# A graph message-passing layer: first pairs' results stored into the message table, scatter order, atom buffers, weight queue and bias chain

## The chip, the cores and the metric

The kernel runs on one core of one Trainium2 chip. The metric is the device time of one execution in microseconds, taken over several executions of the same program; beside them one execution is profiled, and all rows below come from that one.

## The reference, cut to what matters

There are 100,000 atoms with 128 features each and 25,000 edges. The edges are sorted by `dst`. The layer is called with `src` as the index of the receiving atom (`idx_i`) and `dst` as that of the sending one (`idx_j`): a run of edges gathers rows that lie near each other and adds to rows all over the table.

```python
def ssp(x):
    return jax.nn.softplus(x) - LN2
xa = ssp(x)
g = rbf @ W_k2f
xi = ssp(xa @ W_i + b_i)
xj_feat = ssp(xa @ W_j + b_j)
pxj = g * xj_feat[idx_j]
xj = jax.ops.segment_sum(pxj, idx_i, num_segments=n_atoms)
m = xi + xj
for l in range(3):
    y = ssp(m)
    m = m + (ssp(y @ W_res1[l] + b_res1[l]) @ W_res2[l] + b_res2[l])
m = ssp(m)
x = layernorm(x + (u * x + (m @ W_out + b_out)))
```

All of it is float32.

## The kernel before, in words

**Tiling.** The atoms are cut into 49 pairs of 2,048 atoms; a pair is two halves `q` of 1,024 and four units of 512 (`PAIR`, `GROUP`, `HALF`, lines 48 to 56). The edges are cut into 49 groups of 512 (`EG`, `EGROUPS`, lines 60 to 65).

**Two stages.** The first stage computes `xi` for every atom and the message of every edge; the second adds the two, runs the residual layers, the output product and the layer norm. Between them lies a barrier made of semaphores: an edge group can add to any row of the message table, so no row is final before the last group has been added.

**Stage 1** is written out in 51 steps (`edges`, line 245; `step` in each engine's block). In step g the four units of pair g are loaded (`load_x`, two buffers `x_nat`), transposed by TensorE, put through exp and ln on ScalarE, multiplied by `W_i`, put through exp and ln again and stored as `xi` to `atom_layer_results` (`store_xi`, line 302, from two buffers `z`). The same step runs edge group g through the `W_j` product, group g-1 through the edge attributes, and group g-2 through a product with the 0/1 matrix `same`, which sums the messages of one receiver within the group (line 997); VectorE copies the sums to one of `HELD` = 20 buffers `comb` (line 759).

**GpSimd's queue in stage 1** (lines 439 to 443) is a fixed order: the gather of group g (four indirect loads of 128 rows, line 419), and from g = `AHEAD` = 38 on the scatter of group g-38 behind it (four indirect stores that add to the table `message_sums`, line 434). A gather from group 24 on waits until TensorE has consumed the group that used its buffer 24 groups earlier (line 416). A scatter waits for its sums, the first also for the whole table to be filled (line 428), and each one for the scatter before it to have landed (line 431), since two additions to one row must not overlap.

**The table** has 101,376 rows and is filled with -ln 2 by 36 stores on ScalarE's DMA queue, three per step (lines 588 and 589), out of one tile of 128 x 2,816 numbers.

**SyncE's queue** (lines 252 to 386) first loads indices, two halves of x, edge attributes and the 13 weight and bias tensors, then stores the receivers' indices to `source_rows` (line 320), waits for that, and from then on works step by step: the next x, the stores of `xi`, the next attributes and the next 512 receivers, broadcast from one row of `source_rows` to all 128 partitions (`load_srow`, line 266). TensorE's first instructions are the transposes of the indices (line 915), a wait for all 13 weights (line 918), two products for the row biases (line 920) and a wait for VectorE's row biases (line 922); the transposes of x come after.

**After stage 1** VectorE and TensorE run a chain of seven small products that make the biases of the residual layers (lines 783 to 804 and 1011 to 1019). SyncE then waits for all scatters (line 345), loads the first rows of the table, and GpSimd adds `xi` to them (`add_sums`, line 460).

**Stage 2** is a loop over the 49 pairs. Per pair ScalarE does 28 exponentials and 28 logarithms of 128 x 512 numbers (lines 619 and 627), TensorE the products, VectorE the softplus' last step (line 825), the sum with x and the norm's statistics, and GpSimd `add_sums` for the next pair, the two passes over x (lines 449 and 456) and the normalisation (line 485).

Of the kernel before, what the change touches and what calls it, by code (L numbers as in the profile page):

```python
# [33 lines left out]
def gnn_kernel(nc, x, src, dst, edge_attr, w_k2f, w_i, b_i, w_j, b_j, w_res1, b_res1, w_res2, b_res2,  # L34
# [40 lines left out]
    xi_dram = nc.dram_tensor("atom_layer_results", (PAIRS * PAIR, F), fp32, kind="Internal").ap()  # L75
    acc_chunks = acc.rearrange("(p r) f -> p (r f)", p=128)
    src_rows = nc.dram_tensor("source_rows", (EGROUPS, EG), fp32, kind="Internal").ap()

    ctx = ExitStack()
    with ctx:  # L80
# [39 lines left out]
        xe_own = sb("xe_own", [128, 10, ET * F])  # L120
# [8 lines left out]
        same = sb("same", [128, 2, ET, EG])  # L129
# [5 lines left out]
        x_nat = sb("x_nat", [128, 2, TILES, F])  # L135
        xj_nat = sb("xj_nat", [128, 2, TILES, F])
        xi_nat = sb("xi_nat", [128, 2, TILES, F])
        z = sb("z", [128, 2, TILES, F])
# [14 lines left out]
        xe = [xe_own[:, i, :] for i in range(10)]  # L153
# [7 lines left out]

        s_w = sem("weights_loaded")
        s_idx = sem("indices_loaded")
# [6 lines left out]
        s_bv = sem("bias_chain")  # L170
        s_rowb = sem("row_biases_ready")
# [37 lines left out]
        s_sp = [sem("xi_stored_A"), sem("xi_stored_B")]  # L209
# [24 lines left out]
        NW = 13 * 16  # L234
# [15 lines left out]

        @block.sync
        def _(sp):

            full = (EGROUPS - 1) * EG
            sp.wait_ge(s_pad, 1)
# [10 lines left out]
            def load_srow(g):  # L266
                sp.dma_start(srow[:, g % 2, :], src_rows[g:g + 1, :].to_broadcast((128, EG))).then_inc(s_la[g % 2], 16)
# [5 lines left out]
            load_x(0, 0)  # L273
            load_x(0, 1)
            load_attr(0)
            load_attr(1)

            sp.dma_start(wi[:, :], w_i).then_inc(s_w, 16)
            sp.dma_start(wj[:, :], w_j).then_inc(s_w, 16)
            sp.dma_start(wo[:, :], w_out).then_inc(s_w, 16)  # L280
            sp.dma_start(wk[0:K, 0, :], w_k2f).then_inc(s_w, 16)
            sp.dma_start(wk[K:2 * K, 1, :], w_k2f).then_inc(s_w, 16)
            sp.dma_start(w1[:, :, :], w_res1.rearrange("l k f -> k l f")).then_inc(s_w, 16)
            sp.dma_start(w2[:, :, :], w_res2.rearrange("l k f -> k l f")).then_inc(s_w, 16)
            with nc.allow_non_contiguous_dma(reason="bias columns, once"):
                sp.dma_start(braw[:, 0:NRES], b_res1.rearrange("l f -> f l")).then_inc(s_w, 16)
                sp.dma_start(braw[:, NRES:2 * NRES], b_res2.rearrange("l f -> f l")).then_inc(s_w, 16)
            for c, b in enumerate((b_i, b_j, b_out)):
                sp.dma_start(brow[:, c, :], b.rearrange("(o f) -> o f", o=1).to_broadcast((128, F))).then_inc(s_w, 16)
            sp.dma_start(u1[:, :], u.rearrange("(o f) -> o f", o=1).to_broadcast((128, F))).then_inc(s_w, 16)  # L290
# [6 lines left out]
            def load_xi(i, q):  # L297

                sp.dma_start(xi_nat[:, q, :, :], xi_dram[bass.ds(i * PAIR + q * GROUP, GROUP), :]
                             .rearrange("(p j) f -> p j f", j=TILES)).then_inc(s_xi[q], 16)  # L300
# [19 lines left out]
            sp.dma_start(src_rows, irow_f[0:EGROUPS, 1, :, :].rearrange("g j p -> g (j p)")).then_inc(s_scr, 16)  # L320
# [4 lines left out]
            for g in range(1, EGROUPS):  # L325
                next_x(g, 0)
                if g >= 2:
                    store_xi(g - 2, 1)
                next_x(g, 1)
                store_xi(g - 1, 0)  # L330
                if g >= 2:
                    next_edges(g)
# [5 lines left out]

            for q in range(2):
                sp.wait_ge(s_X, UNITS * PAIRS)  # L340
                load_x(0, q)
                sp.wait_ge(s_sp[q], 16 * PAIRS)
                sp.wait_ge(s_xT, EGROUPS)
                load_xi(0, q)
# [9 lines left out]
            def pair(i, base, base_next, base_before):  # L354

                for q in range(2):
# [3 lines left out]
                    load_xi(i + 1, q)  # L360
# [9 lines left out]
            pair(0, 0, PAIR, None)  # L370
            with sp.Fori(1, PAIRS - 2) as i:
                pair(i, i * PAIR, (i + 1) * PAIR, (i - 1) * PAIR)
            pair(PAIRS - 2, (PAIRS - 2) * PAIR, LAST, (PAIRS - 3) * PAIR)
# [16 lines left out]
        def _(pool):  # L390
            nc.gpsimd.memset(irow[:, 0, :], 0)
            nc.gpsimd.memset(wk[:, :, :], 0.0)
            nc.gpsimd.memset(irow[:, 1, :], N).then_inc(s_pad, 1)
            nc.gpsimd.memset(ident[:, :], 0.0).then_inc(s_const, 1)
            nc.gpsimd.memset(start_rows[:, :], -LN2).then_inc(s_start, 1)
            nc.gpsimd.memset(brows[:, :, :, :], 0.0)
            nc.gpsimd.memset(ones[:, :], 1.0)
            nc.gpsimd.memset(negln2[:, :], -LN2)
            nc.gpsimd.memset(minus_half[:, :], -0.5)
            nc.gpsimd.memset(minus_one[:, :], -1.0)  # L400
            nc.gpsimd.memset(eps_row[:, :], EPS)
            nc.gpsimd.memset(mask[:, :], 1.0).then_inc(s_const, 1)
            nc.gpsimd.iota(dump_i[:, :, :], pattern=[[128, ET], [0, 64]], base=DUMP, channel_multiplier=1)
            pool.wait_ge(s_const, 1)
            nc.gpsimd.affine_select(out=ident[:, :], in_=ident[:, :], compare_op=ALU.not_equal, fill=1.0, base=0,
                                    pattern=[[-1, 128]], channel_multiplier=1)
# [5 lines left out]
            def gather(g):  # L412

                slot = g % GATHERED
                if g >= GATHERED:
                    pool.wait_ge(s_xT, g - GATHERED + 1)
                    pool.sem_inc(s_pass, 1)
                for j in range(ET):
                    nc.gpsimd.indirect_dma_start(
                        out=xe[slot][:, j * F:(j + 1) * F], out_offset=None, in_=x,  # L420
                        in_offset=bass.IndirectOffsetOnAxis(ap=dst_i[:, j, g:g + 1], axis=0)
                    ).then_inc(s_ga[slot], 16)

            def scatter(c):

                slot = c % HELD
                if c == 0:
                    pool.wait_ge(s_filled, 16 * CCHUNKS)
                pool.wait_ge(s_comb, c + 1)
# [678 lines left out]
```

## Time and profile before

| | us |
|---|---|
| median of 3 runs | 2378.94 |
| the runs | 2371.01, 2378.94, 2379.3 |
| the profiled execution | 2372.11 |
| its span, first to last instruction | 2370.4 |

Over the span ScalarE is busy for 2015.6 us (85%), TensorE 1992.9 us (84%), GpSimd 1752.8 us (74%), VectorE 1717.2 us (72%). Four views are read below: the span in 40 slices, in which each digit is a tenth of busy time; the busy time of each engine by stretches; the instructions of one engine in order of time, with the idle time ahead of an instruction and what ended it in brackets; and the DMA queues of a stretch. Queue q1 is SyncE's, q10 ScalarE's, q0 GpSimd's.

### The profile page before, as it was taken

The numbers are of one execution on the slowest core, as the hardware profiler recorded it, in microseconds if no ns is written. First come the engines' busy times: TensorE is split into PE (matmuls) and PEld (weight loads), VectorE is DVE, ScalarE is ACT, GpSimd is POOL, SyncE is SP. The second block draws the span as 40 slices with busy tenths as digits, with TensorE's granted clock in tenths as the row PEclk, the third lists the DMA queues.
The fourth block names the chain that finished last, engine by engine and source line by source line (L and its number), as shares of the span: only waits on it lengthen the run. The fifth ranks groups of instructions, "written<-read, shape, count | busy, mean of one in ns | idle before, by whom it ended". The sixth has DMA issues, their size and how long they took to land.

```text
span 2370.4 us, 38198 instructions
## 1 busy us (share of the span) xinstructions
PE 1992.9 (84%) x9191; PEld 1215.3 (51%) x9191; DVE 1717.2 (72%) x4299; ACT 2015.6 (85%) x3726; POOL 1752.8 (74%) x1881
## 2 busy tenths in 40 slices
PE   4676999999930089999999999999999999999996
PEld 3566999999920034444444444444444444444443
DVE  3455899999920068778787788888877887778886
ACT  3455999999910089999999999999999999999996
POOL 7762487565556658888888888888888888888886
PEclk9888999999965599999999999999999999999998
DMA  8999899999942323333333333333333333333331
GB/s 296 399 392 390 288 263 272 248 255 248 246 89 26 28 107 142 142 142 142 134 129 126 126 140 133 142 134 140 142 142 142 142 129 125 127 131 134 141 141 63
DMA packets 141465, 407.38 MB, mean 172 GB/s; under 512 B 18828, under 2 KB 51960, under 8 KB 136777
## 3 DMA queue, kind: packets, MB, share of 16 engines
q1 hardware_dynamic: 101704, 328.79, 38.4%
q0 software_dynamic: 34496, 25.72, 7.6%
q10 hardware_dynamic: 5184, 51.91, 5.4%
q8 instruction: 38, 0.62, 0.1%
q14 instruction: 43, 0.34, 0.0%
HBM read 238.73 MB, written 167.61 MB: 171 GB/s over the span
## 4 chain that ended last, share of the span: by engine, by line
ACT 50%; issue 13%; ACTq 1%; POOL 1%; DVE 0%; PE 0%; POOLq 0%; DVEq 0%
ACT e L619 28%; ACT t L627 22%; ACTq L617 1%; POOL message_sums L434 0%; POOL z L485 0%; ACTq L631 0%; POOL xj_nat L464 0%; POOL rstd L474 0%; DVE stats L859 0%; DVE z L850 0%; PE ps L1053 0%; PE ps L1030 0%; DVE uf L825 0%; DVE mv L868 0%; POOLq L80 0%
## 5 line engine op out<-in xcount | busy, mean ns | idle before, releaser
L1044 PE MATMUL ps<-ug,w 128*128 128x512 f32 x2352 | 1154.2, 614 | 93.1 <-DVE ug L825 93.0
L825 DVE SCALAR_TENSOR_TENSOR ug<-t,ps 128x512 f32<-128x512 f32 x1176 | 767.2, 686 | 366.0 <-ACT t L627 342.7
L619 ACT ACTIVATE e<-ps 128x512 f32<-128x512 f32 x1372 | 778.7, 633 | 157.4 <-PE ps L1030 157.4
L627 ACT ACTIVATE t<-e,expb 128x512 f32<-128x512 f32 x1176 | 815.9, 768 | 3.2
L1044 PEld LDWEIGHTS ps<-ug,w 128*128 128x128 f32 x2352 | 394.3, 188 | 783.1 <-DVE ug L825 641.6
L434 POOL DMA_INDIRECT message_sums<-comb,rows x196 | 310.5, 1584 | 184.9 <-issue 183.4
L464 POOL TENSOR_TENSOR xj_nat<-xj_nat,xi_nat 128x1024 f32<-128x1024 f32 x98 | 231.9, 2367 | 238.0 <-DMA xi_nat<-atom_layer_results 232.9
L485 POOL TENSOR_SCALAR z<-z,rstd,shift 128x128 f32<-128x128 f32 x784 | 338.8, 452 | 21.3 <-POOL shift L480 21.3
L1030 PE MATMUL ps<-ident,xj_nat 128*128 128x128 f32 x784 | 121.8, 279 | 167.2 <-POOL xj_nat L464 157.1
L449 POOL TENSOR_TENSOR x_nat<-x_nat,u 128x1024 f32<-128x1024 f32 x98 | 229.8, 2367 | 5.3 <-DMA x_nat<-in_x_dram 5.3
L719 DVE SCALAR_TENSOR_TENSOR z<-t,ps 128x512 f32<-128x512 f32 x196 | 134.4, 686 | 135.2 <-DMA atom_layer_results<-z 67.9
L456 POOL TENSOR_TENSOR x_nat<-x_nat,brow 128x1024 f32<-128x1024 f32 x98 | 230.9, 2381 | 0.0
L550 ACT ACTIVATE e<-ps 128x512 f32<-128x512 f32 x196 | 117.9, 602 | 126.4 <-PE ps L929 126.2
L929 PEld LDWEIGHTS ps<-wi,ug 128*128 128x128 f32 x1568 | 216.5, 200 | 8.5
L929 PE MATMUL ps<-wi,ug 128*128 128x128 f32 x1568 | 216.9, 284 | 0.0
L1053 PE MATMUL ps<-wo,uf 128*128 128x128 f32 x1568 | 206.9, 275 | 0.4 <-DVE uf L825 0.2
L1053 PEld LDWEIGHTS ps<-wo,uf 128*128 128x128 f32 x1568 | 194.1, 192 | 24.3 <-issue 12.7
L1030 PEld LDWEIGHTS ps<-ident,xj_nat 128*128 128x128 f32 x784 | 91.0, 143 | 207.8 <-issue 157.3
L825 DVE SCALAR_TENSOR_TENSOR uf<-t,ps 128x512 f32<-128x512 f32 x196 | 127.1, 688 | 87.9 <-ACT t L627 87.9
L941 PE MATMUL ps<-ident,x_nat 128*128 128x128 f32 x784 | 124.7, 284 | 70.3 <-DMA x_nat<-in_x_dram 65.6
L859 DVE BATCH_NORM_STATS2 stats<-z 128x6 f32<-128x128 f32 x784 | 169.3, 279 | 0.0
L474 POOL TENSOR_TENSOR rstd<-veps,minus_half 128x8 f32<-128x8 f32 x98 | 160.9, 1642 | 7.7
(105 smaller groups left out, 2279.2 us busy)
## 6 DMA issues: line engine op xcount, KB each, us to landing
x_nat<-in_x_dram SPq DMA_DIRECT2D x196, 512.0 KB, 5.8
message_sums<-start_rows ACTq DMA_DIRECT2D x36, 1408.0 KB
atom_layer_results<-z SPq DMA_DIRECT2D x98, 512.0 KB, 4.6
xi_nat<-atom_layer_results SPq DMA_DIRECT2D x98, 512.0 KB, 4.7
xj_nat<-message_sums SPq DMA_DIRECT2D x98, 512.0 KB, 3.4
out_dram<-z SPq DMA_DIRECT2D x98, 512.0 KB, 2.6
srow<-source_rows SPq DMA_DIRECT2D x49, 256.0 KB
attr<-in_edge_attr_dram SPq DMA_DIRECT2D x48, 128.0 KB
```

The costliest lines, as they stand in the source:

```text
L434: nc.gpsimd.indirect_dma_start(out=acc, out_offset=bass.IndirectOffsetOnAxis(ap=rows[:, slot, j:j + 1], axis=0), in_=comb[:, slot, j * F:( ...
L449: nc.gpsimd.tensor_tensor(out=x_nat[:, q, :, :], in0=x_nat[:, q, :, :], in1=u1[:, :].unsqueeze(1).to_broadcast((128, TILES, F)), op=ALU.mu ...
L456: nc.gpsimd.tensor_tensor(out=x_nat[:, q, :, :], in0=x_nat[:, q, :, :], in1=brow[:, 2, :].unsqueeze(1).to_broadcast((128, TILES, F)), op=A ...
L464: nc.gpsimd.tensor_tensor(out=xj_nat[:, q, :, :], in0=xj_nat[:, q, :, :], in1=xi_nat[:, q, :, :], op=ALU.add).then_inc(s_add, 1)
L485: last = nc.gpsimd.tensor_scalar(z[:, q, j, :], z[:, q, j, :], rstd[:, q, j:j + 1], shift[:, q, j:j + 1], ALU.mult, ALU.add)
L619: nc.scalar.activation(e[:, q, h * HALF:(h + 1) * HALF], ps[:, bank(s, q) + h, :], ACT.Exp, **kw).then_inc(s_exp, 1)
L627: nc.scalar.activation(t[:, q, h * HALF:(h + 1) * HALF], e[:, q, h * HALF:(h + 1) * HALF], ACT.Ln, bias=one).then_inc(s_log, 1)
L825: nc.vector.scalar_tensor_tensor(out=target[:, q, half], in0=t[:, q, half], scalar=CAP, in1=ps[:, lo + h, :], op0=ALU.min, op1=ALU.max).th ...
L929: last = nc.tensor.matmul(o[:, j * F:(j + 1) * F], tiles[:, j * 128:(j + 1) * 128], w, start=False, stop=True, skip_group_check=True)
L1030: last = nc.tensor.matmul(ps[:, bank(2, q) + h, j * 128:(j + 1) * 128], xj_nat[:, q, 4 * h + j, :], ident[:, :], is_transpose=True, start= ...
L1044: nc.tensor.matmul(ps[:, lo + h, :], w, ug[:, q, h * HALF:(h + 1) * HALF], start=bool(s % 2), stop=True, skip_group_check=not s % 2).then_ ...
L1053: last = nc.tensor.matmul(ps[:, 4 * q + 2 + h, j * F:(j + 1) * F], uf[:, q, c * 128:(c + 1) * 128], wo[:, :], start=True, stop=True)
```

## The change

1. The first ten pairs (`DIRECT` = 10) store `xi` straight into `message_sums`; the remaining rows of the table are filled with zero instead of -ln 2, in 40 stores of 1,024 KB, one per unit and so four per step. In stage 2 these ten pairs load only the table; the load of `xi` and `add_sums` are left out. The missing -ln 2 is made up for by the constant 2 in the first logarithm and by the start of the bias chain.
2. GpSimd's order: the gathers of 32 groups, then per scatter two of the four gathers of a group. 22 gather buffers instead of 24, 16 buffers of sums instead of 20. The first scatter also waits for the stores of the first ten pairs.
3. Four buffers for x and four for the results of stage 1 instead of two each; x is loaded two pairs ahead.
4. The weights and biases are loaded on ScalarE's queue; TensorE waits for four of them before the row biases, for the rest later, and transposes the first x and the indices ahead of it.
5. The bias chain is cut into seven links in steps 3 to 10, in a bank that the edge sums use too.
6. `source_rows` holds 16 copies of each row, and the broadcast reads all of them.

```diff
-    GATHERED = 24
-    HELD = 20
-    AHEAD = 38
+    GATHERED = 22
+    HELD = 16
+    AHEAD = 32
+    COPIES = 16
...
-    CROWS = 22
-    CCHUNKS = -(-(DUMP + EG) // (128 * CROWS))
-    ACC_ROWS = 128 * CROWS * CCHUNKS
+    DIRECT = 10
+    LEAD = 3
+    CROWS = 16
+    CCHUNKS = -(-(DUMP + EG - DIRECT * PAIR) // (128 * CROWS))
+    ACC_ROWS = DIRECT * PAIR + 128 * CROWS * CCHUNKS
...
             def store_xi(i, q):
                 sp.wait_ge(s_PU, UNITS * i + 2 * q + 2)
-                sp.dma_start(xi_dram[bass.ds(i * PAIR + q * GROUP, GROUP), :]
-                             .rearrange("(p j) f -> p j f", j=TILES), z[:, q, :, :]).then_inc(s_sp[q], 16)
-
-            def next_x(i, q):
-
-                sp.wait_ge(s_X, UNITS * (i - 1) + 2 * q + 2)
-                load_x(i * PAIR if i < PAIRS - 1 else LAST, q)
+                rows_of = acc if i < DIRECT else xi_dram
+                lo = (i if i < DIRECT else i - DIRECT) * PAIR + q * GROUP
+                sp.dma_start(rows_of[lo:lo + GROUP, :].rearrange("(p j) f -> p j f", j=TILES),
+                             z[:, 2 * (i % 2) + q, :, :]).then_inc(s_sp[2 * (i % 2) + q], 16)
+
+            def next_x(g, q):
+
+                sp.wait_ge(s_X, UNITS * (g - 2) + 2 * q + 2)
+                first_x(g, q)
...
             sp.wait_ge(s_cdve, 1)
-            sp.dma_start(src_rows, irow_f[0:EGROUPS, 1, :, :].rearrange("g j p -> g (j p)")).then_inc(s_scr, 16)
+            sp.dma_start(src_rows, irow_f[0:EGROUPS, 1, :, :].rearrange("g j p -> g (j p)").unsqueeze(1)
+                         .to_broadcast((EGROUPS, COPIES, EG))).then_inc(s_scr, 16)
             sp.wait_ge(s_scr, 16)
...
                 if c == 0:
                     pool.wait_ge(s_filled, 16 * CCHUNKS)
+                    for k in range(4):
+                        pool.wait_ge(s_sp[k], 16 * DIRECT // 2)
                 pool.wait_ge(s_comb, c + 1)
                 if c > 0:
                     pool.wait_ge(s_sc, 16 * ET * c)
...
-            for g in range(EGROUPS + AHEAD):
-                if g < EGROUPS:
-                    gather(g)
-                if g >= AHEAD:
-                    scatter(g - AHEAD)
+
+            for n in range(ET * AHEAD):
+                gather(n)
+            for c in range(EGROUPS):
+                for n in range(ET * AHEAD + 2 * c, min(ET * AHEAD + 2 * c + 2, ET * EGROUPS)):
+                    gather(n)
+                scatter(c)
...
-            def pair(i, last=False):
-                if not last:
+            def pair(i, direct=False, last=False):
+                if not last and not direct:
                     for q in range(2):
                         add_sums(i + 1, q)
...
+            act.dma_start(wi[:, :], w_i).then_inc(s_wa, 16)
+            act.dma_start(wj[:, :], w_j).then_inc(s_wa, 16)
+            for c, b in enumerate((b_i, b_j)):
+                act.dma_start(brow[:, c, :], b.rearrange("(o f) -> o f", o=1).to_broadcast((128, F))).then_inc(s_wa, 16)
...
-                    if u < 3 and 3 * g + u < CCHUNKS:
-                        fill_table(3 * g + u)
+                    if UNITS * g + u < CCHUNKS:
+                        fill_table(UNITS * g + u)
...
-                one = expb[:, s - 2:s - 1] if s > 2 and short else 1.0
+                one = 2.0 if s == 2 else expb[:, s - 2:s - 1] if short else 1.0
...
             def step(g, front, mid, back):
                 p = g % 2
+                if 0 <= g - 1 - LEAD < LINKS:
+                    bias_link(g - 1 - LEAD)
...
-            pe.wait_ge(s_w, NW)
...
+            pe.wait_ge(s_ident, 2)
             atoms0(0, 0)
+            pe.wait_ge(s_cdve, 1)
...
+            pe.wait_ge(s_wa, NWA)
+            pe.wait_ge(s_const, 1)
             nc.tensor.matmul(ps[:, 7, 128:256], negln2[:, :], wi[:, :], start=True, stop=True)
...
             def sums(i, q, h, direct):
...
+                if direct:
+                    pe.wait_ge(s_xj[q], 16 * (i + 1))
+                else:
+                    pe.wait_ge(s_add, 2 * (i - DIRECT) + q + 1)
```

## Rows read from the trace of the kernel before

**Rows 1.** The page: the span in 40 slices of 59.3 us, tenths busy.
```profile
ACT  3455999999910089999999999999999999999996
POOL 7762487565556658888888888888888888888886
```

**Rows 2.** Busy us (instructions) of each engine by stretch; then clock, DMA share, GB/s.
```profile
40.00:240.00 200.00, 138.04 (x912) 129.24 (x911) 100.48 (x231) 107.55 (x205) 111.72 (x117) 0.84 0.99 394
260.00:640.00 380.00, 380.00 (x3138) 370.07 (x3136) 345.99 (x793) 354.45 (x691) 242.45 (x170) 1.00 0.94 256
680.00:820.00 140.00, 0.00 (x0) 0.00 (x0) 0.00 (x0) 0.00 (x0) 86.99 (x56) 0.50 0.31 27
840.00:2349.00 1509.00, 1405.43 (x4672) 652.37 (x4672) 1207.91 (x3099) 1503.99 (x2739) 1225.33 (x1443) 1.00 0.36 133
```

**Rows 3.** GpSimd in order of time: start, us, line, what, idle before; gathers and scatters.
```profile
275.09 1.35 POOL L419 DMA_INDIRECT xi_nat<-in_x_dram,dst_i  x1 [5.94 <-PE ps L969]
...
280.48 1.64 POOL L434 DMA_INDIRECT message_sums<-comb,rows  x1 [0.30 <-issue]
...
291.01 0.94 POOL L419 DMA_INDIRECT xi_nat<-in_x_dram,dst_i  x1 [0.30 <-issue]
...
411.92 1.62 POOL L434 DMA_INDIRECT message_sums<-comb,rows  x1 [0.57 <-issue]
...
423.64 1.55 POOL L434 DMA_INDIRECT message_sums<-comb,rows  x1 [4.51 <-issue]
...
648.70 1.55 POOL L434 DMA_INDIRECT message_sums<-comb,rows  x1 [3.87 <-issue]
...
682.36 1.55 POOL L434 DMA_INDIRECT message_sums<-comb,rows  x1 [2.64 <-issue]
...
820.38 1.55 POOL L434 DMA_INDIRECT message_sums<-comb,rows  x1 [2.46 <-issue]
```

**Rows 4.** All engines in order of time, from the last scatter to stage 2.
```profile
829.23 8.11 SPq L294 DMA_DIRECT2D xj_nat<-message_sums  x3
832.56 4.64 POOL L464 TENSOR_TENSOR xj_nat<-xj_nat,xi_nat 128x1024 f32<-128x1024 f32 x2 [5.06 <-DMA xj_nat<-message_sums]
835.05 1.94 PE L1030 MATMUL ps<-ident,xj_nat 128*128 128x128 f32 x8 [156.84 <-POOL xj_nat L464]
```

**Rows 5.** DMA queues from 40 to 240 us: packets, MB, share of the engines' time.
```profile
q10 hardware_dynamic: 4495, 45.01, 55.1%
q1 hardware_dynamic: 8836, 25.63, 33.0%
q0 software_dynamic: 3892, 7.96, 10.9%
```

**Rows 6.** The page's DMA issues: count, KB each, us to landing where known.
```profile
x_nat<-in_x_dram SPq DMA_DIRECT2D x196, 512.0 KB, 5.8
message_sums<-start_rows ACTq DMA_DIRECT2D x36, 1408.0 KB
...
srow<-source_rows SPq DMA_DIRECT2D x49, 256.0 KB
```

**Rows 7.** All engines in order of time, the first 30 us.
```profile
15.64 0.33 SPq L320 DMA_DIRECT2D source_rows<-irow_f  x1
21.07 0.80 SPq L267 DMA_DIRECT2D srow<-source_rows  x2
...
21.30 0.80 PE L920 MATMUL ps<-wi,negln 128*128 128x128 f32 x2 [12.21 <-DMA u<-in_L_gnn_u_dram]
...
26.67 1.97 PE L941 MATMUL ps<-ident,x_nat 128*128 128x128 f32 x8 [4.15 <-DVE irow_f L706]
```

**Rows 8.** DMA queues from 517 to 518 us, while a broadcast of receivers lands.
```profile
q1 hardware_dynamic: 61, 0.13, 114.6%
```

**Rows 9.** TensorE in order of time: the transposes of gathered edge group 12.
```profile
251.14 0.60 PE L969 MATMUL ps<-ident,xj_nat 128*128 128x128 f32 x4
```

**Rows 10.** All engines in order of time: VectorE's last copy of sums.
```profile
669.62 0.69 DVE L759 COPY comb<-ps 128x512 f32<-128x512 f32 x1 [4.22 <-DMA message_sums<-comb,rows]
```

More of the change, by code:

```diff
@@ L150, in gnn_kernel @@
         shift = sb("shift", [128, 2, TILES])
-        xe = [xe_own[:, i, :] for i in range(10)]
+        xe = [xe_own[:, i, :] for i in range(8)]
         xe += [n[:, q, 4 * h:4 * h + 4, :].rearrange("p j f -> p (j f)")
@@ L160, in gnn_kernel @@
         ps = ctx.enter_context(nc.psum_tensor("ps", [128, 8, 512], fp32))
+        s_wa = sem("first_weights_loaded")
         s_w = sem("weights_loaded")
+        s_ident = sem("identity_made")
+        s_link = sem("bias_link_read")
+        s_xl = [sem(f"x_loaded_{i}") for i in range(4)]
         s_idx = sem("indices_loaded")
@@ L208, in gnn_kernel @@
         s_PU = sem("xi_ready")
-        s_sp = [sem("xi_stored_A"), sem("xi_stored_B")]
+        s_sp = [sem(f"xi_stored_{i}") for i in range(4)]
         s_x = [sem("x_loaded_A"), sem("x_loaded_B")]
@@ L248, in edges, with same_block @@
                 step(g, g < EGROUPS, 1 <= g <= EGROUPS, g >= 2)
+        LINKS = 2 * NRES + 1
+        def same_block(p, j, first, end):
+            o = 128 * (j * (j + 1) // 2)
+            return same[:, p, o + first * 128:o + end * 128]
         @block.sync
@@ L325, in _ @@
             for g in range(1, EGROUPS):
[L326 to L329, printed above, removed]
+                for q in range(2):
+                    if g + 1 < PAIRS:
+                        next_x(g + 1, q)
+                    if q == 0 and g >= 2:
+                        store_xi(g - 2, 1)
                 store_xi(g - 1, 0)
@@ L401, in _ @@
             nc.gpsimd.memset(eps_row[:, :], EPS)
+            nc.gpsimd.iota(dump_i[:, :, :], pattern=[[128, ET], [0, 64]], base=DUMP, channel_multiplier=1)
             nc.gpsimd.memset(mask[:, :], 1.0).then_inc(s_const, 1)
[L403 to L406, printed above, removed]
             pool.wait_ge(s_const, 2)
@@ L410, in _, with gather @@
             pool.wait_ge(s_cdve, 2)
-            def gather(g):
+            def gather(n):
+                g, j = n // ET, n % ET
                 slot = g % GATHERED
-                if g >= GATHERED:
+                if g >= GATHERED and j == 0:
                     pool.wait_ge(s_xT, g - GATHERED + 1)
                     pool.sem_inc(s_pass, 1)
[L418 to L422, printed above, removed]
+                nc.gpsimd.indirect_dma_start(
+                    out=xe[slot][:, j * F:(j + 1) * F], out_offset=None, in_=x,
+                    in_offset=bass.IndirectOffsetOnAxis(ap=dst_i[:, j, g:g + 1], axis=0)
+                ).then_inc(s_ga[slot], 16)
             def scatter(c):
@@ L428, in scatter @@
                     pool.wait_ge(s_filled, 16 * CCHUNKS)
+                    for k in range(4):
+                        pool.wait_ge(s_sp[k], 16 * DIRECT // 2)
                 pool.wait_ge(s_comb, c + 1)
@@ L508, in pair @@
                     add_bias(i, q)
-            with pool.Fori(1, PAIRS - 1) as i:
+            with pool.Fori(1, DIRECT - 1) as i:
+                pair(i, direct=True)
+            with pool.Fori(DIRECT - 1, PAIRS - 1) as i:
                 pair(i)
@@ L1078, in _ @@
                     layer(0, s, q)
-            with pe.Fori(1, PAIRS) as i:
-                pair(i)
+            with pe.Fori(1, DIRECT) as i:
+                pair(i, True)
+            with pe.Fori(DIRECT, PAIRS) as i:
+                pair(i, False)
             for q in range(2):
```

265 lines of the change are left out of this document (146 added, 119 removed).

## Prediction

> **What bounds the kernel now.** I read the 40 slices first. ScalarE's row has a hole behind the tenth slice in which GpSimd works on [rows 1], so the kernel is two stages with something between. The stretches then give each part its limit [rows 2]. From 40 to 240 us the DMA engines are busy 0.99 of the time at 394 GB/s and every compute engine is well under full: stage 1 waits for bytes. From 260 to 640 us TensorE is busy all of the time at full clock (2.4 GHz). From 680 to 820 us no compute engine but GpSimd runs. From 840 to 2349 us ScalarE is busy 1504 of 1509 us, and its work there is a fixed count of exponentials and logarithms.
>
> The hole is read in GpSimd's queue [rows 3]. The first scatter goes out at 280.48, behind the gather of group 38 that waited 5.94 us for TensorE to free its buffer; the last group starts at 820.38. Between them lie 48 intervals, of three kinds. Scatters 0 to 10, with a whole gather group ahead of each: (411.92 - 280.48) / 10 = 13.14 us. Scatters 11 to 31, in stage 1 without gathers: (648.70 - 423.64) / 20 = 11.25. Scatters 34 to 48, nothing else running: (820.38 - 682.36) / 14 = 9.86. A group's four issues take 4 x 1.55 + 3 x 0.30 = 7.1 us; the rest is the wait until the scatter before has landed: about 4.1 us beside stage 1, 2.7 in the quiet. Behind the last one come the load of the table, `add_sums` and the first product of stage 2 at 835.05 [rows 4]. So what sets the end is: start of the first scatter, 48 periods, hand-over, 1510 us of ScalarE, tail. Stage 1 itself ends about 670 [rows 10], 150 us before the chain that started in it.
>
> **The change, part by part.** I work out when the first scatter starts, then the periods.
>
> *Start of the first scatter.* It will wait for the fill, for ten pairs' stores and, through half a gather group, for step 10. The fill shrinks from 36 x 1,408 KB = 51.9 MB [rows 6] to 40 x 1,024 KB = 41.9 MB. A step moves four halves of 512 KB, 256 KB of receivers and 128 KB of attributes (512 edges x 64 numbers): 2.49 MB; a gather 128 rows of 512 B, 64 KB. Check on before: by step 12 at 251 us [rows 9], 51.9 + 12.5 x 2.49 + 145 gathers x 0.0655 + 1.2 for weights and indices = 94 MB, at 394 GB/s 238 us, so 13 us were lost at the head. After, by step 10: 41.9 + 11 x 2.49 + 1.05 (x one pair ahead) + 130 x 0.0655 + 1.2 + 1.6 (sixteen copies of the receivers) = 81.7 MB, 207 us.
>
> The head: TensorE now waits 12.21 us for the last of thirteen weights and makes the first transposes of x at 26.67 [rows 7]. Afterwards it needs four tensors from a queue of their own, ScalarE's, which has nothing else to do before the first x. I take 5 us of the 13 as still lost (between 0 and 13). ScalarE issues nine more loads ahead of its first fill; the fill chunks are queued behind them, and after those the exponentials, but x has yet to be transposed. That gives 212 us, and 213 for the store of pair 9, which is issued in step 10. Bounds: 200 us, if the head is full and the sixteen copies make the broadcasts cheap; 245, if x, now asked for two pairs ahead, takes bandwidth that the fill had. For the first: 61 packets of a broadcast take 1.146 us of 16 engines, 0.30 us for 2 KB, while the fill moves its 10 KB packets in 0.39 us [rows 5, 8], so a step spends about 2.4 us of all engines on receivers and could spend under 1. For the second: q10 got 55% and q1 33% while both were asking [rows 5]; smaller fill packets shift that a little towards x. I take 213, near the total of bytes, because the engines were never idle.
>
> On the sixteen copies the Trainium skill speaks against the change. "DMA: Bandwidth & Descriptors", section "Why a DMA increments its semaphore by 16 and not by 1", says that a transfer runs on the largest number of engines up to 16 that divides its outermost count; for 49 rows that is 7. The small store takes 5.4 us from issue to the load that waits for it [rows 7]; no run here shows its engines. By that rule 1.6 MB would hold SyncE's queue for some 9 us more (an estimate by 7/16 of 394 GB/s), against 4 us at the full rate; the sum stays, since the first two pairs' x are issued ahead of it.
>
> *The periods.* A gather costs GpSimd 0.94 + 0.30 = 1.25 us [rows 3], two 2.5 us, less than the 4.1 us wait that stands behind each scatter in stage 1. So they lie beside the wait, and the period stays near 11.25; I take 11.6, as their rows go through the same queue and make the landing a little later. If that cover is gone they cost up to 2.5 us each time. Bounds: 9.86 + 0.2 = 10.1 (the quiet period with 2.5 us in place of the 2.7 us wait) and 13.8 (two gathers added in full); four gathers in their place gave 13.14. 17 groups remain, so 34 scatters carry two gathers.
>
> Chain: 213 + 34 x 11.6 = 607 us. Stage 1: from step 12 to its last copy took 669.6 - 251.1 = 418.5 us [rows 9, 10]; with step 10 at 205 and 11 us a step, step 12 is at 227 and the end at 645. By then (645 - 607) / 11.25 = 3.4 more scatters are out; the remaining 10.6 x 9.86 = 105 us. The last group starts at 750 in place of 820.4: **-70.4 us**.
>
> *Hand-over.* The first ten pairs need no `add_sums`: 4.64 / 2 = 2.3 us between load and first product [rows 4]: **-2.3**.
>
> *Nothing:* the load of `xi` and the 20 `add_sums` of the first ten pairs beyond that, since ScalarE is full in stage 2 whatever GpSimd does [rows 2]; the constant in the logarithm; the bias chain, which lay beside the scatters after 670 and now lies in steps 3 to 10, where all engines wait for bytes. Each link makes TensorE wait for VectorE once more before the sums of a step, with the transposes of that step queued behind; about 1 us each in eight steps (between 0 and 2), inside steps of 19 us. Sixteen buffers of sums: VectorE waits 4.22 us for a scatter at the end today [rows 10]. After, sum 48 needs scatter 32, landed at 213 + 33 x 11.6 = 596, and is made at about 645. 22 gather buffers: the last gathers go out at 213 + 33 x 11.6 = 596 and step 48 comes at 227 + 36 x 11 = 623. Both hold by some 30 to 50 us; and a stall of stage 1 up to 100 us would still end under the scatters.
>
> Sum: 2372.1 - 70.4 - 2.3 = **2299 us**, against the profiled execution, which lies 6.8 us under the median; the runs of before differ by 8 us, so I leave it there.
>
> **The rivals.**
>
> *Fast scatters.* With cheaper broadcasts and no fill the landing falls to the quiet 2.7 us, and two gathers cover it: 213 + 34 x 10.1 + 14 x 9.86 = 694, 2372 - 126 - 2 = 2244. Against it: q0 shares the engines with x and stores at a DMA share of 0.94 all through [rows 2]. The Trainium skill, same page, section "Anatomy of one DMA", puts the fixed cost of such a transfer at about 2.0 us, nearly all of it the write's receipt; by that rule this would be the likeliest case. The trace agrees in the quiet only: 2.7 us there, 4.1 beside stage 1 [rows 3].
>
> *Gathers that don't hide, or a late fill.* With 13.14: 213 + 447 + 138 = 798, 2347. With the fill at 245 and 11.6: 777, 2326.
>
> *No gain.* The gathers add in full, 13.8: 213 + 469 + 138 = 820, 2370. Then the new order has only moved the gathers into the chain and the change doesn't do what it says.
>
> *Slower.* The loads two pairs ahead keep q1 always asking, and the fill, on which all scatters wait, falls behind; stage 1 then runs ahead, which nobody needs. It decides when the first scatter starts later than 213 + 73 = 286 us, that is when the fill gets under 41.9 MB / 280 us = 150 GB/s. At a third of the bandwidth, 131 GB/s, it lands at 325, and with 23 scatters at 11.6 and 25 at 10.0 the last starts at 842: 2372 + 22 - 2 = 2392. Against it: with every queue asking, q10 had 225 GB/s [rows 5].
>
> **How the numbers follow.** Forecast (2265 to 2325 of its own) 0.64; fast scatters 0.12; gathers half hidden or late fill 0.14; no gain 0.06; slower 0.04. The range, 2255 to 2345, leaves out the extreme of the fast case, no gain and slower. About 0.5% is what a measurement of this kernel can tell from no change: faster 0.90, same 0.06, slower 0.04.
>
> **What would show it.** Right: a first scatter near 213, an idle time of 1 to 2 us between second gather and scatter, the hole in ScalarE's row near 100 us wide, stage 2 at 1510 us. Wrong: a fill that lands after 245; waits of 0.3 us ahead of each scatter (gathers too long) or periods near 10; a stage 2 that changes by more than 5 us; a wait of VectorE on scatters well before the end.

## The result and the profile after

The changed kernel takes 2294.45 us (median of four, 2287.44 to 2304.06) beside 2379.12 us for the kernel before (2371.01 to 2381.32): a ratio of 0.9653, with a 95% interval of 0.9604 to 0.9701. Forecast were 2299 us. The profiled execution took 2288.6 us, its span 2286.9 us, 83.5 us less than before's 2370.4; the forecast had 72.7.

The slices of the page, ScalarE and GpSimd, answer to [rows 1]:

```profile
ACT  3556999999910899999999999999999999999995
POOL 7763777777666366677888888888888888788886
```

The hole in ScalarE's row is still there and narrower. By stretches (busy time and instructions of TensorE, its weight loads, VectorE, ScalarE, GpSimd; then clock, DMA share, GB/s), beside [rows 2]:

```profile
40.00:200.00 160.00, 101.97 (x730) 98.31 (x743) 84.20 (x205) 82.17 (x160) 102.20 (x107) 0.81 1.02 402
...
260.00:600.00 340.00, 337.59 (x2759) 331.06 (x2805) 309.15 (x709) 317.12 (x618) 260.69 (x184) 1.00 0.97 264
```

The fill phase is again at the DMA engines' rate, 402 GB/s, but over by 210 us instead of 250. After it TensorE is full at the higher clock, with the DMA engines at 0.97. The width of the hole is ScalarE's idle time ahead of the first exponential of stage 2; two groups of before (first fence) and of after (second), from the end of stage 1 to the last logarithm:

```profile
L627 ACT ACTIVATE t<-e,expb 128x512 f32<-128x512 f32 x1176 | 815.9, 768 | 3.2
L619 ACT ACTIVATE e<-ps 128x512 f32<-128x512 f32 x1372 | 778.7, 633 | 157.4 <-PE ps L1030 157.4
```

```profile
L663 ACT ACTIVATE t<-e,expb 128x512 f32<-128x512 f32 x1176 | 815.9, 768 | 3.2
L655 ACT ACTIVATE e<-ps 128x512 f32<-128x512 f32 x1372 | 778.9, 633 | 110.2 <-PE ps L1091 110.2
```

From 157 to 110 us. Before has 17.87 us more of it, ahead of a small exponential of the bias chain at 679.06, which in the changed kernel lies in stage 1; and ScalarE's stage 1 ends some 20 us earlier (640.5 against 661.2). The busy sums and means are the same to a fifth of a microsecond, so stage 2's work on ScalarE did not change. GpSimd's queue of after, in order of time, beside [rows 3]: the first two scatters with the two gathers between them, scatter 34 (the first without gathers) and the last group.

```profile
217.94 1.63 POOL L455 DMA_INDIRECT message_sums<-comb,rows  x1 [5.13 <-issue]
...
223.59 1.54 POOL L455 DMA_INDIRECT message_sums<-comb,rows  x1 [0.30 <-issue]
225.43 1.02 POOL L438 DMA_INDIRECT xj_nat<-in_x_dram,dst_i  x1 [0.30 <-issue]
226.76 0.98 POOL L438 DMA_INDIRECT xj_nat<-in_x_dram,dst_i  x1 [0.30 <-issue]
228.69 1.63 POOL L455 DMA_INDIRECT message_sums<-comb,rows  x1 [0.96 <-issue]
...
594.59 1.55 POOL L455 DMA_INDIRECT message_sums<-comb,rows  x1 [3.64 <-issue]
...
737.00 1.55 POOL L455 DMA_INDIRECT message_sums<-comb,rows  x1 [3.30 <-issue]
```

The chain starts 62.5 us earlier than before's 280.48 and its last group 83.4 us earlier. The 34 periods with two gathers take (594.59 - 217.94) / 34 = 11.08 us each, and ahead of nearly every one of these scatters about 1 us of idle time is left behind the second gather (median 0.99, in 4 of 33 it is 0.3): the gathers lie inside the wait. Behind the last group the load of the table leads straight to TensorE, as [rows 4] show it for before with `add_sums` between:

```profile
746.09 7.25 SPq L307 DMA_DIRECT2D xj_nat<-message_sums  x4
...
749.58 3.40 PE L1091 MATMUL ps<-ident,xj_nat 128*128 128x128 f32 x16 [102.44 <-DMA xj_nat<-message_sums]
```

From the last group's first issue to TensorE: 14.7 us before, 12.6 after. Stage 1 ended at 647, 22 us earlier than before, with 100 us to go to stage 2.

One thing at the head was not foreseen in its size. SyncE's queue in order of time, the store of the sixteen copies and the first load that waits for it (first fence, beside [rows 7]), and TensorE's wait for that load (second):

```profile
10.40 0.95 SPq L335 DMA_DIRECT2D source_rows<-irow_f  x1
...
36.68 2.17 SPq L281 DMA_DIRECT2D srow<-source_rows  x2
```

```profile
46.62 0.69 PE L1015 MATMUL ps<-ident,attr 128*128 128x128 f32 x2 [10.32 <-DMA srow<-source_rows]
```

The queue stands for 26.3 us, where the small store held it for 5.4 and the prediction's estimate comes to about 14. TensorE stands for 10.32 us for the receivers.

### The profile page after: what moved, and what is told of

It is laid out like the page before. It is cut to its first block, busy times and chain, and to the rows that moved or that the text cites. A ratio compares the mean times of both kernels' runs of the same rounds, so it can differ in the third digit from the quotient of the medians.

```text
span 2286.9 us, 38141 instructions
## 1 busy us (share of the span) xinstructions
PE 1969.3 (86%) x9118; PEld 1201.0 (53%) x9191; DVE 1716.4 (75%) x4298; ACT 2013.3 (88%) x3726; POOL 1712.0 (75%) x1861
## 4 chain that ended last, share of the span: by engine, by line
ACT 52%; issue 14%; ACTq 1%; POOL 1%; DMA 0%; DVE 0%; PE 0%; POOLq 0%; DVEq 0%; SPq 0%
ACT e L655 29%; ACT t L663 22%; ACTq L653 1%; POOL message_sums L455 0%; POOL z L508 0%; ACTq L667 0%; DMA message_sums<-comb,rows 0%; DMA xj_nat<-message_sums 0%; POOL rstd L497 0%; DVE stats L908 0%; DVE z L899 0%; PE ps L1114 0%; PE ps L1091 0%; DVE uf L874 0%; DVE mv L917 0%
## 5 line engine op out<-in xcount | busy, mean ns | idle before, releaser
L455 POOL DMA_INDIRECT message_sums<-comb,rows x196 | 315.3, 1609 | 129.6 <-issue 127.1
L487 POOL TENSOR_TENSOR xj_nat<-xj_nat,xi_nat 128x1024 f32<-128x1024 f32 x78 | 184.7, 2367 | 179.9 <-DMA xi_nat<-atom_layer_results 179.9
L472 POOL TENSOR_TENSOR x_ring<-x_ring,u 128x1024 f32<-128x1024 f32 x98 | 230.3, 2377 | 104.0 <-DMA x_ring<-in_x_dram 103.9
L479 POOL TENSOR_TENSOR x_ring<-x_ring,brow 128x1024 f32<-128x1024 f32 x98 | 231.0, 2392 | 0.0
L965 PEld LDWEIGHTS ps<-wi,ug 128*128 128x128 f32 x1568 | 209.9, 195 | 8.0
L965 PE MATMUL ps<-wi,ug 128*128 128x128 f32 x1568 | 210.1, 278 | 3.3 <-issue 0.4
L899 DVE TENSOR_TENSOR z<-ps,x_ring 128x512 f32<-128x512 f32 x196 | 134.7, 688 | 8.0 <-issue 1.1
```

Source lines behind the costliest of these rows:

```text
L455: nc.gpsimd.indirect_dma_start(out=acc, out_offset=bass.IndirectOffsetOnAxis(ap=rows[:, slot, j:j + 1], axis=0), in_=comb[:, slot, j * F:( ...
L472: nc.gpsimd.tensor_tensor(out=x_nat[:, q, :, :], in0=x_nat[:, q, :, :], in1=u1[:, :].unsqueeze(1).to_broadcast((128, TILES, F)), op=ALU.mu ...
L479: nc.gpsimd.tensor_tensor(out=x_nat[:, q, :, :], in0=x_nat[:, q, :, :], in1=brow[:, 2, :].unsqueeze(1).to_broadcast((128, TILES, F)), op=A ...
L487: nc.gpsimd.tensor_tensor(out=xj_nat[:, q, :, :], in0=xj_nat[:, q, :, :], in1=xi_nat[:, q, :, :], op=ALU.add).then_inc(s_add, 1)
L965: last = nc.tensor.matmul(o[:, j * F:(j + 1) * F], tiles[:, j * 128:(j + 1) * 128], w, start=False, stop=True, skip_group_check=True)
```

## The experiments

"Kernel" below is the changed kernel unless it says before; "first scatter", "period" (mean of the first 34) and "last group" are read from GpSimd's queue as above, in the one execution of each kernel that was profiled. Two series of the kernel itself gave medians of 2294.45 and 2291.9 us, with executions from 2287 to 2304, so in the time alone a difference under some ten microseconds is not told from none. Its first scatter lies between 217.9 and 221.8 us in the four traces that leave the head and the order as they are.

**One copy of the receivers.**

```diff
-    COPIES = 16
+    COPIES = 1
```

> The changed kernel with one copy of the receivers in place of sixteen. Theory (bytes set the first scatter): a broadcast again takes about 2.4 us of all DMA engines a step in place of about 1, ten steps make 14 us more before the table is full; against that the head gets some 5 us back, because SyncE's queue is held for about 5 us by the small store and not for 26. First scatter at 222 to 228 in place of 218, periods near 11.3, time 2302 to 2310. Rival (the sixteen copies cost more than they bring): first scatter at 205 to 212, periods as before at 11.1, time 2282 to 2289.

2299.94 us (2290.96 to 2302.45), 0.9673 (0.9651 to 0.9694). GpSimd's queue of this kernel in order of time:

```profile
211.84 1.63 POOL L455 DMA_INDIRECT message_sums<-comb,rows  x1 [10.38 <-DMA atom_layer_results<-z]
...
609.55 1.55 POOL L455 DMA_INDIRECT message_sums<-comb,rows  x1 [4.60 <-issue]
...
750.37 1.55 POOL L455 DMA_INDIRECT message_sums<-comb,rows  x1 [3.27 <-issue]
```

Neither story holds as a whole. The first scatter comes where the rival put it, 6 us earlier and not later: the fill did not miss the cheaper broadcasts, and the head, freed from the store (10.74 to 16.24), gained. But the periods are 11.70 us in place of 11.08; the other traces with sixteen copies and two gathers, as far as they leave x and the fill alone, have 11.03 to 11.13. The sixteen copies pay later, in the wait for the landing ahead of each scatter: 34 x 0.6 = 21 us for 6 us at the head. Counted from the packet records of the traces (start, size and duration of each packet), a 2 KB packet of the broadcasts takes 0.136 us on average from 260 to 600 us with one copy, 0.101 with sixteen. This is read from one trace of the kernel with one copy: its profiled execution is 13.9 us longer, its median 5.5, and the executions overlap.

**Four gathers per scatter.**

```diff
-                for n in range(ET * AHEAD + 2 * c, min(ET * AHEAD + 2 * c + 2, ET * EGROUPS)):
+                for n in range(ET * AHEAD + 4 * c, min(ET * AHEAD + 4 * c + 4, ET * EGROUPS)):
```

> The changed kernel with four gathers per scatter (17 scatters carry a whole group) in place of two (34 scatters carry half a group). Theory (two gathers fit into the wait for the landing, four do not): 17 periods of 13.1 in place of 11.1, about +34 us, less some 4 because three scatters move into the quiet; last scatter starts near 767, time 2324. Rival (a gather costs GpSimd's queue its issue time wherever it stands, 68 of them in either order): no difference, 2294.

2322.25 us (2320.43 to 2323.19), 0.9778 (0.9761 to 0.9794). GpSimd's queue: the first scatters of groups 1, 18, 35 and the last.

```profile
222.64 1.64 POOL L455 DMA_INDIRECT message_sums<-comb,rows  x1 [8.94 <-issue]
...
439.47 1.56 POOL L455 DMA_INDIRECT message_sums<-comb,rows  x1 [3.46 <-issue]
...
632.10 1.56 POOL L455 DMA_INDIRECT message_sums<-comb,rows  x1 [2.60 <-issue]
...
774.23 1.56 POOL L455 DMA_INDIRECT message_sums<-comb,rows  x1 [2.61 <-issue]
```

That is 17 periods of 12.75 us with four gathers, and behind them 17 of (632.10 - 439.47) / 17 = 11.33 us with none, beside the same stage 1. So two gathers, at 11.08, add nothing to the period of a scatter without gathers, and four add 1.4 us. The time has the theory's size, within 2 us; the last group stands 7 us later than it said. The same 68 gathers cost 28 us more in the median when they stand four to a wait that has room for about three (an estimate: a wait of 4.1 us, 1.3 us a gather).

**The saved bytes put back.**

```diff
-                act.dma_start(acc_chunks[:, c * CROWS * F:(c + 1) * CROWS * F], start_rows[:, :]).then_inc(s_filled, 16)
+                where, k = (acc_chunks, c) if c < CCHUNKS else (spare, c - CCHUNKS)
+                act.dma_start(where[:, k * CROWS * F:(k + 1) * CROWS * F], start_rows[:, :]).then_inc(s_filled, 16)
...
-                    if UNITS * g + u < CCHUNKS:
+                    if UNITS * g + u < CCHUNKS + EXTRA:
...
-                    pool.wait_ge(s_filled, 16 * CCHUNKS)
+                    pool.wait_ge(s_filled, 16 * (CCHUNKS + EXTRA))
```

> The changed kernel with ten more stores of 1,024 KB on ScalarE's queue, into rows that nobody reads, and the first scatter waiting for them too: the bytes that the stored pairs save are put back. Theory (the chain that starts with the table's fill sets the end): first scatter 26 to 34 us later, at 244 to 252, and the time longer by the same, 2320 to 2328. Rival (the chain has slack, stage 1 or the hand-over sets the end): 2294 to 2300.

2324.8 us (2318.88 to 2331.22), 0.9791 (0.9767 to 0.9816). GpSimd's queue, first and last group:

```profile
251.04 1.63 POOL L457 DMA_INDIRECT message_sums<-comb,rows  x1 [38.15 <-DMA atom_layer_results<-z]
...
774.08 1.55 POOL L457 DMA_INDIRECT message_sums<-comb,rows  x1 [3.34 <-issue]
```

10.5 MB more move the first scatter by 33 us, the last by 37 and the median by 30 (the profiled execution by 36): as expected, and what comes first in the chain comes out at its end.

**Without the last eight scatters.**

```diff
-            for c in range(EGROUPS):
+            for c in range(EGROUPS - 8):
...
-            sp.wait_ge(s_sc, EGROUPS * ET * 16)
+            sp.wait_ge(s_sc, (EGROUPS - 8) * ET * 16)
```

> The changed kernel without the last eight scatters, so the messages of the last eight edge groups are left out of the table; everything else is computed, their sums too. Theory (the chain of scatters sets the start of stage 2, one period of 9.7 us in the quiet for each): 78 us less, stage 2 starts near 672 in place of 750, time 2217. Rival (something else, such as the end of stage 1 at 647 with its stores and loads, would come next and hold the start): stage 2 starts at 690 or later, time over 2235.

2218.12 us (2215.94 to 2223.82), 0.9345 (0.9319 to 0.9372), and 2217 were expected. This kernel leaves the messages of eight edge groups out of the table. ScalarE's exponentials of stage 2:

```profile
L655 ACT ACTIVATE e<-ps 128x512 f32<-128x512 f32 x1372 | 779.4, 634 | 32.5 <-PE ps L1091 32.0 <-PE ps L1105 0.4
```

Its hole is 32 us, 78 less than in the kernel. So these eight periods at the end of the chain are paid in full, and nothing else stands within them; what would come next is the end of stage 1 at 650.

**x asked for one pair ahead.**

```diff
-            first_x(1, 0)
-            first_x(1, 1)
...
-                sp.wait_ge(s_X, UNITS * (g - 2) + 2 * q + 2)
+                sp.wait_ge(s_X, UNITS * (g - 1) + 2 * q + 2)
...
-                    if g + 1 < PAIRS:
-                        next_x(g + 1, q)
+                    next_x(g, q)
```

> The changed kernel with x asked for one pair ahead, as before, in place of two; the four result buffers stay. Theory (until the table is full stage 1 waits for bytes, later for TensorE): the first scatter stays within 212 to 226, the last at 737 to 745, time 2290 to 2302. Rival (the loads two pairs ahead are what keeps the DMA engines full and so bring the scatters forward): first scatter at 235 or later, time over 2310.

2305.1 us (2297.39 to 2312.81), 0.9694 (0.9654 to 0.9734): between the two. First scatter 228.15, period (619.49 - 228.15) / 34 = 11.51, last group 760.51. The first part has a reason in the trace: the second pair's x stands behind the 24 us for which SyncE's queue waits for the sixteen copies, and the second edge group is transposed at 54.05 us in place of 35.69. The four buffers cover that hold. Why the periods, too, are 0.4 us longer is not settled by this run. (x takes 5.4 us to land from 260 to 600 us, but that does not explain it: in two traces of the kernel itself it takes 4.5 and 5.8, with periods of 11.08 and 11.03.)

**The additions put back in stage 2.**

```diff
+            pool.wait_ge(s_sc, 16 * ET * EGROUPS)
...
+                if direct:
+                    for q in range(2):
+                        nc.gpsimd.tensor_tensor(out=comb[:, 2 * q:2 * q + 2, :], in0=comb[:, 4 + 4 * q:6 + 4 * q, :],
+                                                in1=comb[:, 6 + 4 * q:8 + 4 * q, :], op=ALU.add)
```

> The changed kernel with the work of the left-out additions put back on GpSimd in eight of the first ten pairs: two additions of 128x1024 numbers each, on buffers that are free by then, 16 x 2.37 = 38 us. Theory (ScalarE is full in stage 2 and GpSimd has time to spare): no difference, 2288 to 2300. Rival (the left-out additions are part of the gain): up to 38 us longer, 2332.

2297.86 us (2293.04 to 2312.71), 0.9694 (0.9653 to 0.9734). GpSimd was busy for 35.5 us more over the span (1747.5 against 1712.0); the last group of scatters stood at 742.50, 5.5 us later than in the kernel's profile, and the span is 4.4 us longer. From the last group to the end it took 1548.8 us, against 1549.9 in the kernel. Nothing of the 38 us reached the end.

**The store of the copies in 48 rows and 1.**

```diff
-            sp.dma_start(src_rows, irow_f[0:EGROUPS, 1, :, :].rearrange("g j p -> g (j p)").unsqueeze(1)
-                         .to_broadcast((EGROUPS, COPIES, EG))).then_inc(s_scr, 16)
-            sp.wait_ge(s_scr, 16)
+            for lo, hi in ((0, 48), (48, EGROUPS)):
+                sp.dma_start(src_rows[lo:hi], irow_f[lo:hi, 1, :, :].rearrange("g j p -> g (j p)").unsqueeze(1)
+                             .to_broadcast((hi - lo, COPIES, EG))).then_inc(s_scr, 16)
+            sp.wait_ge(s_scr, 32)
```

> The changed kernel with the sixteen copies of the receivers stored in two transfers, 48 rows and 1 row, in place of one of 49. By the Trainium skill's page DMA: Bandwidth & Descriptors, 49 rows run on 7 engines and 48 on 16. Theory: the hold of SyncE's queue between that store and the first broadcast falls from 26 us to 8 to 14, step 1 comes some 8 us earlier, the first scatter 3 to 8 us earlier, time 2286 to 2291. Rival (the store shares the engines with weights, fill and gathers and is late for that): hold near 26 us, 2294.

2293.33 us (2289.34 to 2296.79), 0.9658 (0.9641 to 0.9674). The queue stood for 22.8 us (10.53 to 33.34), where it stands for 24.1 to 35.5 us in the kernels that keep the one store; the first scatter came at 220.76. The theory's 8 to 14 us did not come, and the rival is the nearer. It is not for want of a wider spread: by the packet records more than eight of the store's 2 KB packets are under way at once for 0.1 us with 49 rows and for 6.6 us with 48 and 1. What else holds 1.6 MB beside weights, fill and gathers for that long is not shown.

**Four copies, and the order in which they are read.**

```diff
-    COPIES = 16
+    COPIES = 4
```

> The changed kernel with four copies of the receivers. One copy gave a first scatter at 211.8 and periods of 11.70 us, sixteen 217.9 and 11.08. Theory (many readers of one 2 KB row are slow, and a few copies are enough to spread them): SyncE's queue is held about 9 us, first scatter at 212 to 215, periods 11.1 to 11.3, time 2288 to 2296. Rival (each copy counts, the gain grows with their number up to sixteen): periods of 11.5 to 11.7, time 2297 to 2302.

2339.84 us (2335.74 to 2345.36), 0.9857 (0.983 to 0.9885): worse than one copy and worse than sixteen, which neither story allowed. First scatter 229.48, period 12.28 (one trace). The same four copies in another order:

```diff
-                sp.dma_start(srow[:, g % 2, :], src_rows[g, :, :].unsqueeze(1)
-                             .to_broadcast((COPIES, 128 // COPIES, EG))).then_inc(s_la[g % 2], 16)
+                sp.dma_start(srow[:, g % 2, :], src_rows[g, :, :].unsqueeze(0)
+                             .to_broadcast((128 // COPIES, COPIES, EG))).then_inc(s_la[g % 2], 16)
```

> Four copies as in the run before, but the broadcast walks them the other way round: 32 times over the 4 copies in place of 4 times 32 readings of one. By the Trainium skill's page DMA: Bandwidth & Descriptors a transfer runs on the largest number of engines up to 16 that divides its outermost count: 4 before, 16 now. Theory (four engines for each broadcast made the four copies slow, the copies themselves spread the reading well enough): SyncE's queue held about 11 us, first scatter at 209 to 214, periods 11.1 to 11.4, time 2283 to 2294. Rival (a row read by 32 is slow by itself): periods of 11.7 or more, time 2298 or more.

2286.5 us (2281.51 to 2290.55), 0.9624 (0.9603 to 0.9645). First scatter 213.58, period 11.11. Loads and stores from 260 to 600 us with the median time to landing, four copies read four by 32 (first fence) and 32 by four (second):

```profile
atom_layer_results<-z SPq DMA_DIRECT2D x62, 512.0 KB, 6.3
x_ring<-in_x_dram SPq DMA_DIRECT2D x62, 512.0 KB, 7.8
```

```profile
x_ring<-in_x_dram SPq DMA_DIRECT2D x62, 512.0 KB, 3.9
atom_layer_results<-z SPq DMA_DIRECT2D x61, 512.0 KB, 4.0
```

The bytes, the copies and the readings of each are the same; only the order of the counts differs. In the one x lands twice as late and the stores 6.3 us after their issue in place of 4.0; no trace with another order of reading has x above 5.8 or the stores above 4.4. The Trainium skill states the reason in "DMA: Bandwidth & Descriptors", section "Why a DMA increments its semaphore by 16 and not by 1": the outermost count, 4 or 32, sets how many engines share a transfer. The runs agree with it, and so do the packet records from 260 to 600 us: more than five of the broadcasts' packets are under way at once for 0.5 us with four by 32, for 38 us with 32 by four; some of them are under way for 137 us with the one and for 65 with the other.

**Weights back on SyncE's queue.** All thirteen loads moved, in their order, behind the attributes of the first groups:

```diff
+            sp.dma_start(wi[:, :], w_i).then_inc(s_wa, 16)
+            sp.dma_start(wj[:, :], w_j).then_inc(s_wa, 16)
...
-            act.dma_start(wi[:, :], w_i).then_inc(s_wa, 16)
-            act.dma_start(wj[:, :], w_j).then_inc(s_wa, 16)
```

> The changed kernel with all weights and biases back on SyncE's queue, behind the attributes and ahead of the second pair's x; TensorE's waits stay split in four and nine. Theory (at the head the first gathers and the broadcast of receivers come last, not the weights; later bytes decide): the first sums of x start a few us later, first scatter within 218 to 224, time 2292 to 2300. Rival (the queue is what the head waits for): first scatter at 228 or later, time 2305.

2300.79 us (2292.41 to 2310.76), 0.9687 (0.965 to 0.9723). The store of the copies goes out at 17.88 in place of 10.40 and the first broadcast at 53.37; the first scatter at 227.59, ten later than in the kernel, with the same period (11.10). The first scatter fell to the rival's place, the median between the two. ScalarE's queue for the weights is worth six to ten microseconds at the first scatter, by which trace of the kernel it is held against; in the time, 6 us with intervals that overlap.

**The kernel and four copies side by side.**

> The changed kernel once more, as the measure for the run beside it on the same chip. Both theories: first scatter 217 to 223, last 736 to 743, time 2290 to 2300.

> Four copies of the receivers with the broadcast on all engines, as in e10_copies4_outer, beside the changed kernel on the same chip. Theory (the smaller store frees the head, the periods stay): first scatter 211 to 216, 5 to 7 us ahead of the changed kernel's, time 4 to 10 us shorter. Rival (what e10 showed was the spread between runs): times within 3 us of each other.

2291.9 us (2287.27 to 2300.69) for the kernel, 0.9654 (0.9629 to 0.9679); 2282.8 us (2280.02 to 2289.26) with four copies read 32 by four, 0.9615 (0.9593 to 0.9638). First group of the kernel (first fence) and of the four copies (second):

```profile
218.33 1.63 POOL L455 DMA_INDIRECT message_sums<-comb,rows  x1 [7.26 <-issue]
```

```profile
210.08 1.63 POOL L455 DMA_INDIRECT message_sums<-comb,rows  x1 [4.05 <-DVE comb L829]
```

8 us at the first scatter, 9 us in the median, the time as the theory said and the first scatter a microsecond earlier: the version with four copies beats the kernel, though by little, and the executions overlap at the edge. SyncE's queue stands for 10.7 us with four copies, 31.5 in this trace of the kernel. TensorE's wait for the receivers at the head, 13.4 us in this trace of the kernel, is not found in the one with four copies.

## Why the prediction was right, step by step

**What bounds it** held. Three runs bear on it from three sides: bytes ahead of the chain (+33 us at the first scatter, +30 in the time), scatters left out of it (78 us expected, 76 measured against the kernel's median), and work beside stage 2 (38 us in, none out that stands clear of the spread).

**Start of the first scatter: 213 forecast, 217.9 measured**, and within four microseconds of that wherever the head was left alone (218.3, 221.5, 221.8). The sum of bytes was good: 402 GB/s at a share of 1.02. As forecast it was the tenth pair's store that came last, issued at 211.38, and not the fill: ScalarE's queue had moved its last packet by 209. The missed term is the hold of SyncE's queue, 26.3 us, which the sum had left out because two pairs' x were issued ahead: they covered it in part, but the receivers came late (TensorE's 10.32 us) and the loads and stores behind them too. With a hold of 10.7 us, the run with four copies starts at 210.08; about 3 of these 8 us are its 1.2 MB fewer at 402 GB/s.

**Periods: 11.6 forecast, 11.08 measured.** That the gathers hide was right: with none the period is 11.33, in the run with four gathers per scatter. By the run with one copy, the size was off because the cheaper broadcasts were counted in the wrong place: the prediction gave them to the fill, as the lower bound of the first scatter, and left the landing of the scatters as it was. That run has 11.70 us. So the term of 34 x 11.6 = 394 us was 376.7, 18 us less. This rests on one trace with one copy; the 11.33 us with sixteen copies and no gathers, no less than the 11.25 of before with one, does not show it, so how far the copies shorten a landing stays open. The first scatter came 5 us later than forecast, so the last group stood at 737, 13 us ahead of the 750 forecast. The two errors have opposite signs, and that the total came within 11 us owes something to it.

**Behind scatter 34**, 143 us forecast, 737.00 - 594.59 = 142.4 measured; **end of stage 1**, 645 forecast, 647.2 measured; **hand-over**, -2.3 forecast, -2.1 measured; **stage 2**, none forecast: ScalarE's first to last instruction took 1512.5 us before and 1511.9 after. The tail behind it took 2.6 us more, which the sum had at nothing. Together: -83.4 - 2.1 - 0.6 + 2.6 = -83.5 us.

**One reading was wrong, without effect.** The prediction takes VectorE's 4.22 us in [rows 10] for a wait for a scatter. The last sums needed only the buffer that scatter 28 (counted from 0) had read, and scatter 29, which waits for it, went out at 626.7, 43 us before that copy; what ended last was TensorE's own product, which ran from 665.46 to 669.58. In the changed kernel, too, the sixteen buffers were no limit: the scatter that the last sums needed had landed by 583.3 and they were copied at 647.18.

**The rivals.** *Fast scatters* did not come: beside stage 1 the wait behind a scatter is about 3.7 us (1.1 idle and 2.6 of gathers), and 4.1 where no gathers stand in it, not the 2.5 us that it is with the other engines quiet, so the Trainium skill's fixed cost of about 2.0 us ("DMA: Bandwidth & Descriptors", "Anatomy of one DMA") is near only when nothing else runs. *Gathers that don't hide* is what four gathers to a scatter do, 12.75 us against 11.33 with none; two have room. *Late fill* and *slower*: the x loads two pairs ahead did not starve the fill; asking one pair ahead made the first scatter later, not earlier. *No gain* is excluded by the interval.

**Where the parts of the change went.** The stored pairs are worth their bytes ahead of the chain, some 30 us, and 2 us at the hand-over; the additions that they save in stage 2 are worth nothing measurable, and the loads that they save there were not put back. With the bytes put back the last packet of the fill is moved at 249.8, as in the kernel before (249.9), and the first scatter goes out right behind it, at 251.04 in place of 280.48. So about 33 of the 62.5 us at the start are the bytes', and 29 belong to the other parts. GpSimd's order is the nearest cause of these: before, the first scatter stood behind a gather that waited for TensorE's step 14, now it stands behind one that waits for step 10. It was not tried alone. The two gathers per scatter are worth 28 us against four. In one pair of traces the sixteen copies give 21 us in the periods and take 6 at the head. The buffers for x and the weights' queue are worth six to ten us each at the first scatter; for the buffers the reason is the hold that the copies make. The bias links were not tried by themselves, nor the smaller numbers of buffers for gathers and sums.

## What to carry to other kernels

When a serial chain spans two stages, a change is worth what it does to the chain's first link, its period and its last link; work that is saved beside it, however much, can be worth nothing. A cheaper transfer can be paid out wherever something waits for a landing beside it, so look for it in the waits of other queues and not only in the sum of bytes. Fill the wait of a serial step with as much other work as the wait has room for, and no more.

## What the runs showed of the hardware that was not expected

The order of the counts in a broadcast's source changed a kernel's time by 53 us (2339.84 against 2286.5) with the same bytes and the same rows read as often; x beside it landed in 7.8 us and in 3.9 (4.8 when the second was run again). Reading one 2 KB row 128 times is dear: a packet of such a broadcast took 0.136 us on average beside stage 1, against 0.118 and 0.120 with four copies read by all and 0.097 to 0.104 in the traces with sixteen, and in the one trace with one copy a scatter's period is 0.6 us longer. How long x takes to land does not show it: 5.8 us with one copy, 4.4 to 5.8 with sixteen. And a store of 1.6 MB in 2 KB pieces, which at the rate of the fill would take 4 us, held its queue for 23 to 35 us among other traffic, where 0.4 MB took 11 to 13 and 98 KB took 5.4.
